# Graph attention over eight heads and its last layers: heads in pairs side by side in the array's columns, transposed output

## The diff under test

`gat_phase` and `mlp_phase` become one function. Heads are taken in pairs. The scale of a neighbour (`amp`) goes into Wh ahead of the matmuls, in small ScalarE operations, so that the tile `prob` is one VectorE operation, max with a scalar and then product with the edges, on the row `source` itself. For each chunk of 512 columns the two heads of a pair write to PSUM partitions 0 to 63 and 64 to 127 of the same bank, in separate matmuls of 64 weight columns each. The softmax sums come from matmuls of their own (`add_up`), whose weights are one column of `amp` repeated 32 times and whose outputs lie at partitions 0, 32, 64 and 96. Three pairs of `prob` tiles are in use instead of two tiles. The sums are inverted by way of DRAM, spread over 64 partitions each, and multiplied in; the output stays transposed (features on partitions), as the first dense layer reads it. The fourth pair is done in two halves of 1024 rows, and the dense layers follow in an order in which the first two groups of 512 rows go ahead of the others. Lines starting with a blank are unchanged; the two old functions, shown above, are removed.

```diff
-        enc = hold("enc", [P, NT, D])
-        with ExitStack() as scope:
-            sb = lambda n, s, d=F32: scope.enter_context(nc.sbuf_tensor(n, s, d))
-            Wh = sb("Wh", [P, NT, HEADS, HID + 1])
-            dst, dst_low, dst_neg = (sb(n, [P, NT, HEADS]) for n in ("dst", "dst_low", "dst_neg"))
-            src_bias = sb("src_bias", [P, HEADS])
-            heads_phase(nc, io, Wh, dst, dst_low, dst_neg, src_bias, ident, x2_dram, l2_dram, x3_dram, src_dram, tiled)
-            gat_phase(nc, ident, Wh, edge, dst, dst_low, dst_neg, src_bias, enc, src_dram)
-        mlp_phase(nc, io, enc, ident, x3_dram, out, tiled)
+        Wh = hold("Wh", [P, HEADS, NT, HID])
+        amp, reach = hold("amp", [P, NT, HEADS]), hold("reach", [P, NT, HEADS])
+        src_bias = hold("src_bias", [P, HEADS])
+        heads_phase(nc, io, Wh, amp, reach, src_bias, ident, x2_dram, l2_dram, x3_dram, src_dram, tiled)
+        gat_mlp_phase(nc, io, Wh, edge, amp, reach, src_bias, src_dram, x3_dram, out, tiled)
...
+AMP_SHIFT, REACH_SHIFT = 30.0, 66.0
...
-            chain.last_of([nc.vector.tensor_tensor(dst[:, i, :], dst[:, i, :], top_all[:], ALU.subtract) for i in range(NT)])
-            chain(nc.vector.tensor_scalar(dst_low[:], dst[:], SLOPE, -SHIFT, ALU.mult, ALU.add))
-            chain(nc.vector.tensor_scalar(dst[:], dst[:], SHIFT, None, ALU.add))
-            chain(nc.vector.tensor_scalar(src_bias[:], top_all[:], 1 - SLOPE, -2 * SHIFT, ALU.mult, ALU.add))
+            chain(nc.vector.tensor_tensor(dst[:], dst[:], top_all[:].unsqueeze(1).broadcast_to([P, NT, HEADS]), ALU.subtract))
+            chain.last_of([nc.vector.tensor_scalar(amp[:], dst[:], AMP_SHIFT, None, ALU.add),
+                           nc.vector.tensor_scalar(reach[:], dst[:], SLOPE - 1, -REACH_SHIFT, ALU.mult, ALU.add),
+                           nc.vector.tensor_scalar(src_bias[:], top_all[:], 1 - SLOPE, -REACH_SHIFT, ALU.mult, ALU.add)])
             dve.sem_inc(bias_done, 1)
-            dve.wait_ge(s_emptied, N // 512 + 2)
-            chain(nc.vector.tensor_scalar(dst_neg[:], dst_low[:], -1.0, None, ALU.mult))
...
-                    nc.scalar.copy(Wh[:, i, :, 0:HID], psM[i % 2][:, :].rearrange("p (h d) -> p h d", h=HEADS)).then_inc(m_emptied, 1)
+                    nc.scalar.copy(Wh[:, :, i, :], psM[i % 2][:, :].rearrange("p (h d) -> p h d", h=HEADS)).then_inc(m_emptied, 1)
...
-            for t in (dst, dst_low):
+            for t in (amp, reach):
                 nc.scalar.activation(t[:], t[:], ACT.Exp).then_inc(s_emptied, 1)
...
-def gat_phase(nc, ident, Wh, edge, dst, dst_low, dst_neg, src_bias, enc, src_dram):
-def mlp_phase(nc, io, enc, ident, x3_dram, out, tiled):
...
+def gat_mlp_phase(nc, io, Wh, edge, amp, reach, src_bias, src_dram, x3_dram, out, tiled):
+    _, HEADS, NT, HID = Wh.shape
+    N = edge.shape[2]
+    D, C = HEADS * HID, 512
+    KT, T, PAIRS = D // P, 4, HEADS // 2
+    passes = [(p, 0, N) for p in range(PAIRS - 1)] + [(PAIRS - 1, 0, N // 2), (PAIRS - 1, N // 2, N)]
+    Q, LAST = len(passes), len(passes) - 1
+    chunks = [(hi - lo) // C for _, lo, hi in passes]
+    first_use = [sum(chunks[:q]) for q in range(Q)]
+    ACC_USES = sum(chunks)
+    RING, DEEP = 6, 3
...
+        source = sb("source", [P, 2, 2, N])
+        prob = sb("prob", [P, 2 * DEEP, N])
+        encT, low, spread = sb("encT", [P, PAIRS, N]), sb("low", [P, N]), sb("spread", [P, N])
+        sums_sb, inv_sb = sb("sums_sb", [P, 2, C]), sb("inv_sb", [P, 2 * N // P])
+        b1, b2, b3 = sb("b1", [P, 2]), sb("b2", [P, 1]), sb("b3", [P, 2])
+        acc = [scope.enter_context(nc.psum_tensor(f"e_acc{b}", [P, C], F32)) for b in range(RING)]
+        psS = [scope.enter_context(nc.psum_tensor(f"e_psS{b}", [P, C], F32)) for b in range(2)]
...
+        layer_room = prob[:, DEEP:2 * DEEP, :].rearrange("p s n -> p (s n)")
...
+        x_room = Wh[:, 0:HEADS - 2, :, :].rearrange("p h n d -> p (h n d)")
+        X_BUFS = 3
...
+        order = [("1", 0), ("1", 1), ("2", 0), ("2", 1), ("3", 0), ("3", 1), ("4", 0), ("1", 2), ("4", 1), ("1", 3),
+                 ("2", 2), ("2", 3), ("3", 2), ("3", 3), ("4", 2), ("4", 3)]
...
+            def turn_sums(q):
+                n = chunks[q]
+                for b in range(banks[q]):
+                    sp.wait_ge(s_emptied, first_bank[q] + b + 1)
+                    there = (sums_dram[q][b].rearrange("(c n) -> c n", n=C) if banks[q] == 2 else
+                             sums_dram[q].rearrange("e (c n) -> (e c) n", n=C))
+                    sp.dma_start(there, sums_sb[0:P:32, b, :]).then_inc(sums_out, 16)
+                sp.wait_ge(sums_out, 16 * (first_bank[q] + banks[q]))
+                wide = 2 * n * C // P
+                flat = lambda ap: ap.rearrange("e (r w) -> (e r) w", w=wide)
+                sp.dma_start(inv_sb[:, 0:wide], flat(sums_dram[q])).then_inc(sums_in, 16)
+                sp.wait_ge(inv_done, q + 1)
+                sp.dma_start(flat(inv_dram[q]), inv_sb[:, 0:wide]).then_inc(inv_out, 16)
+                sp.wait_ge(inv_out, 16 * (q + 1))
+                if q:
+                    sp.wait_ge(scaled, first_piece[q])
+                for e in range(2):
+                    sp.dma_start(spread[e * HID:(e + 1) * HID, 0:n * C], inv_dram[q][e].partition_broadcast(HID)).then_inc(spread_in, 16)
...
+            def raise_source(p):
+                act.wait_ge(src_in[p % 2], 32 * (p // 2 + 1))
+                for e in range(2):
+                    row = source[:, p % 2, e, :]
+                    nc.scalar.activation(row, row, ACT.Exp, scale=1 - SLOPE,
+                                         bias=src_bias[:, 2 * p + e:2 * p + e + 1]).then_inc(src_ready, 1)
+            def scale_heads(p):
                 for j in range(NT):
+                    for h in (2 * p, 2 * p + 1):
+                        nc.scalar.activation(Wh[:, h, j, :], Wh[:, h, j, :], ACT.Copy, scale=amp[:, j, h:h + 1]).then_inc(wh_scaled, 1)
+            def empty(q):
+                p, lo, _ = passes[q]
+                for b in range(banks[q]):
+                    act.wait_ge(s_filled, 4 * (first_bank[q] + b + 1))
+                    if q:
+                        act.wait_ge(sums_out, 16 * first_bank[q])
+                    nc.scalar.copy(sums_sb[:, b, :], psS[(first_bank[q] + b) % 2][:, :]).then_inc(s_emptied, 1)
+                for c in range(chunks[q]):
+                    use = first_use[q] + c
+                    act.wait_ge(acc_filled, 2 * (use + 1) - q - (c + 1 == chunks[q]))
+                    if c + 1 == chunks[q]:
+                        act.wait_ge(prob_used, NT * (q + 1))
+                    nc.scalar.copy(encT[:, p, lo + c * C:lo + (c + 1) * C], acc[use % RING][:, :]).then_inc(acc_emptied, 1)
+            def elu(q):
+                p = passes[q][0]
+                for n, (lo, hi) in enumerate(pieces[q]):
+                    k = first_piece[q] + n
+                    act.wait_ge(scaled, k + 1)
+                    if q:
+                        act.wait_ge(enc_done, first_piece[q])
+                    nc.scalar.activation(low[:, lo:hi], encT[:, p, lo:hi], ACT.Relu, scale=-1.0).then_inc(neg_done, 1)
+                    act.wait_ge(neg_done, k + 1)
+                    nc.scalar.activation(low[:, lo:hi], low[:, lo:hi], ACT.Exp, scale=-1.0).then_inc(low_done, 1)
+            raise_source(0)
+            scale_heads(0)
+            raise_source(1)
+            scale_heads(1)
+            for q in range(Q):
+                empty(q)
+                elu(q)
+                if q + 2 < PAIRS:
+                    raise_source(q + 2)
+                    scale_heads(q + 2)
...
+            def invert(q):
+                wide = 2 * chunks[q] * C // P
+                dve.wait_ge(sums_in, 16 * (q + 1))
+                nc.vector.reciprocal(inv_sb[:, 0:wide], inv_sb[:, 0:wide]).then_inc(inv_done, 1)
+            def normalise(q):
+                p, first, _ = passes[q]
+                dve.wait_ge(spread_in, 32 * (q + 1))
+                dve.wait_ge(acc_emptied, first_use[q] + chunks[q])
+                for lo, hi in pieces[q]:
+                    nc.vector.tensor_tensor(encT[:, p, lo:hi], encT[:, p, lo:hi], spread[:, lo - first:hi - first],
+                                            ALU.mult).then_inc(scaled, 1)
+            def finish_elu(q):
+                p = passes[q][0]
+                for n, (lo, hi) in enumerate(pieces[q]):
+                    dve.wait_ge(low_done, first_piece[q] + n + 1)
+                    nc.vector.scalar_tensor_tensor(out=encT[:, p, lo:hi], in0=low[:, lo:hi], scalar=1.0, in1=encT[:, p, lo:hi],
+                                                   op0=ALU.subtract, op1=ALU.max).then_inc(enc_done, 1)
+            for q in range(Q):
+                p, lo, hi = passes[q]
                 for j in range(NT):
+                    n = q * NT + j
+                    for e in range(2):
+                        h = 2 * p + e
+                        if j == 0:
```

(253 more changed lines are left out.)

127 lines of the change are left out of this document (removed).

## What the kernel has to compute

```python
def _L3_gnn_ref(x, adj, W, a1, a2, W1, b1, W2, b2, W3, b3, W4, b4):
    Wh = jnp.einsum('nf,hfd->hnd', x, W)                    # 8 heads, 2048 x 64
    e_src = jnp.einsum('hnd,hd->hn', Wh, a1)
    e_dst = jnp.einsum('hnd,hd->hn', Wh, a2)
    e = jax.nn.leaky_relu(e_src[:, :, None] + e_dst[:, None, :], 0.2)
    e = jnp.where(adj[None] > 0, e, NEG)
    att = jax.nn.softmax(e, axis=-1)
    h = jnp.einsum('hnm,hmd->hnd', att, Wh)
    h = jax.nn.elu(h)
    enc = jnp.transpose(h, (1, 0, 2)).reshape(x.shape[0], -1)
    out = jax.nn.relu(enc @ W1.T + b1)                      # 512 -> 256
    out = jax.nn.relu(out @ W2.T + b2)                      # 256 -> 128
    out = jax.nn.relu(out @ W3.T + b3)                      # 128 -> 256
    return out @ W4.T + b4                                  # 256 -> 512
...
h = jnp.maximum(_layernorm(x, axis=-1), 0.0)
x = x + _L3_gnn_ref(h, adj, ...)
```

## The kernel as it stood

| | |
|---|---|
| time, median of 3 runs (lowest to highest) | 3290.28 us (3289.78 to 3291.56) |
| profiled execution: span | 3294.6 us |
| TensorE matmul busy, share of the span | 2843.2 us, 86% |
| VectorE busy, share of the span | 2212.9 us, 67% |
| ScalarE busy, share of the span | 1738.1 us, 53% |
| mean granted TensorE clock | 0.924 of full speed |

### Its profile

The page is one execution under the profiler, slowest core; times in us unless marked ns, Lnnn a source line. Parts: engine busy times, 40 slices in busy tenths (PEclk is TensorE's granted clock), DMA queues, the critical chain, the costliest instruction groups (busy, mean ns, idle before and its releaser), DMA issues. The chain is left out here.

```text
span 3294.6 us, 22818 instructions
## 1 busy us (share of the span) xinstructions
PE 2843.2 (86%) x7232; PEld 1229.3 (37%) x7232; DVE 2212.9 (67%) x2949; ACT 1738.1 (53%) x2391; POOL 25.1 (1%) x41
## 2 busy tenths in 40 slices
PE   5497899997788879989887789999999579999977
PEld 2133444443343334444333334444444233333323
DVE  5599898999934998989998244123223566666642
ACT  2687778777644867878767111111112136666632
POOL 0000000000000000000000000000000000000000
PEclk9598999999897889999898889999999789999989
DMA  3321011100002111101000221122233410000011
GB/s 144 150 70 50 26 33 31 35 26 7 7 13 101 48 42 31 39 27 39 18 20 13 68 95 51 64 84 95 77 115 102 182 42 13 26 13 26 0 57 65
DMA packets 120749, 176.61 MB, mean 54 GB/s; under 512 B 9144, under 2 KB 75576, under 8 KB 115512
## 3 DMA queue, kind: packets, MB, share of 16 engines
q1 hardware_dynamic: 120640, 175.23, 16.0%
HBM read 141.58 MB, written 33.62 MB: 53 GB/s over the span
## 5 line engine op out<-in xcount | busy, mean ns | idle before, releaser
L446 DVE SCALAR_TENSOR_TENSOR g_junk<-g_prob,g_trial 128x2048 uint8<-128x2048 f32 x504 | 1172.2, 2351 | 11.9
L662 PE MATMUL g_psum<-feat,g_PT 128*128 128x512 f32 x1024 | 492.3, 632 | 55.7 <-ACT g_PT L497 55.7
L1495 PE MATMUL e_acc<-e_prob,Wh 128*65 128x512 f32 x1024 | 444.3, 595 | 20.1 <-DVE e_prob L1471 14.8
L638 PE MATMUL g_psum<-feat,g_adj_T 128*128 128x512 f32 x1024 | 448.8, 596 | 0.0
L1471 DVE SCALAR_TENSOR_TENSOR e_prob<-e_above,dst_low,edge 128x2048 f32<-128x2048 f32 x128 | 300.8, 2351 | 151.6 <-PE e_acc L1495 142.0
L1444 ACT ACTIVATE e_above<-e_source,dst_neg,dst 128x2048 f32<-128x2048 f32 x128 | 267.3, 2095 | 140.8 <-DVE e_prob L1471 140.5
L519 ACT ACTIVATE g_junk_act<-g_prob,g_neg_trial 128x2048 uint8<-128x2048 f32 x168 | 336.4, 2002 | 5.4
L518 ACT ACTIVATE g_junk_act<-g_prob,g_neg_trial 128x2048 uint8<-128x2048 f32 x168 | 336.9, 2006 | 2.5
L662 PEld LDWEIGHTS g_psum<-feat,g_PT 128*128 128x128 f32 x1024 | 199.3, 202 | 284.5 <-issue 219.6
L638 PEld LDWEIGHTS g_psum<-feat,g_adj_T 128*128 128x128 f32 x1024 | 197.2, 193 | 250.6 <-issue 248.9
L1495 PEld LDWEIGHTS e_acc<-e_prob,Wh 128*65 128x65 f32 x1024 | 140.5, 138 | 317.8 <-issue 295.6
(11 more groups left out here) (184 smaller groups left out, 2698.0 us busy)
## 6 DMA issues: line engine op xcount, KB each, us to landing
g_adj_T<-in_adj_t_dram SPq DMA_DIRECT2D x256, 128.0 KB, 2.3
a_adj_rows<-in_adj_dram SPq DMA_DIRECT2D x16, 1024.0 KB, 8.9
t_adj_rows<-in_adj_dram SPq DMA_DIRECT2D x16, 1024.0 KB, 8.2
t_adj_T<-in_adj_t_dram SPq DMA_DIRECT2D x16, 1024.0 KB, 6.0
y_scratch<-g_y_row SPq DMA_DIRECT2D x32, 256.0 KB, 2.0
e_source<-src SPq DMA_DIRECT2D x8, 1024.0 KB, 4.7
a_xin<-in_x_dram SPq DMA_DIRECT2D x4, 1024.0 KB, 9.4
g_u<-in_l_u_dram SPq DMA_DIRECT2D x4, 1024.0 KB, 11.9
```

Source lines behind the costliest of these rows:

```text
L446: link(nc.vector.scalar_tensor_tensor(out=junk[:, t % 2, :], in0=prob[:, slot, :], scalar=trial[:, t:t + 1], in1=prob[:, slot, :], op0=ALU ...
L638: mm = nc.tensor.matmul(ps[:, :], adj_T[:, n % RING, jj, :], Xf[:, j, :], start=False, stop=(j == NT - 1))
L662: mm = nc.tensor.matmul(ps[:, :], PT[:, nPT % 2, n * P:(n + 1) * P], Xa[:, j, :], start=(j == 0), stop=(j == NT - 1))
L1495: mm = nc.tensor.matmul(acc[:, c * 512:(c + 1) * 512], Wh[:, j, h, :], prob[:, n % 2, c * 512:(c + 1) * 512], start=(j == 0), stop=(j == N ...
```

## Measured

Run time went down by 5.0%.

| | before | after |
|---|---|---|
| time, median (lowest to highest) | 3290.92 us (3289.78 to 3291.69, 4 runs) | 3125.07 us (3122.74 to 3126.06, 4 runs) |
| profiled execution: span | 3294.6 us | 3124.3 us |
| first to last attention matmul | 455.5 us | 348.5 us |
| end of the last attention matmul to the end of the last addition | 130.5 us | 70.2 us |

The ratio is 0.9497, 95% interval 0.9485 to 0.9508: faster by 165.9 us. The two spans differ by 170.3 us: 107.0 us in the attention, 60.3 us behind it, and 3.1 us because the first attention matmul starts at 2703.1 us, not at 2706.2 us.

The account below looks back on a forecast made before the run. TensorE was taken to bound the attention, unchanged at 440 us; behind it 77 us instead of 130 us, turning and switches cancelling: 3290 - 53 = 3237 us, range 3115 to 3340 us.

Parts of the forecast that it names:

- TensorE bounds the attention, VectorE stays hidden: Attention: TensorE sets the time, 6.9 us per source tile of two heads; VectorE needs 4.7 us; ScalarE's large pass goes.
- Two heads side by side halve the values: Attention, weighted values: a source tile's sixteen records for two heads run two at a time in different columns.
- The sums run only two at a time: Attention, softmax sums: sixteen records per source tile, two at a time; with the values 6.9 us, 440 us in all, as before.
- four sums side by side: Attention, other case: four sums at once, source tile 5.2 us, 110 us less, 3127 us; no separate chance given.
- Switching columns and no turning (transposing) of sums cancel: Dropped turning of sums and added switches between column layouts should about cancel; no size given to either.
- 77 us behind the attention instead of 130 us: Last attention matmul to last addition: 160 records need 69 us, 77 us allowed instead of 130 us, 53 us less.
- The allowance of 8 us for gaps: Behind the attention: the 8 us between the 69 us of records and the 77 us allowed.

## Review

### Why the prediction was right in direction and too small

The measured cause of the gain in the attention is that matmuls in different columns of the array run at the same time: two heads of 64 columns, and four sums of 32 columns. The attention became 107.0 us shorter by it (348.5 instead of 455.5 us); another 60.3 us were gained behind it. With both heads put into the same columns in 14 of 16 source tiles, and nothing else changed, the kernel took 3315.1 us instead of 3125.1 us; that is more than the 3290.9 us of the kernel before. With the sums 64 columns wide, so that two run at a time instead of four, it took 3219.1 us. In these two runs matmuls that share columns also add to the same rows of PSUM. That this is not the limit is seen in the changed kernel itself: it writes the values of four chunks to four banks, and still only two records run side by side.

Forecast were 3237 us, a gain of 53 us, all of it behind the attention; measured were 3125.07 us, a gain of 165.9 us. The direction was right for a reason that held; the larger part of the gain comes from the attention, which was put down as unchanged.

- *TensorE bounds the attention, VectorE stays hidden.* Right. TensorE was busy for 345 of the 348.5 us from the first to the last attention matmul. VectorE had 309 us of work, as before, and stayed hidden but for 3.8 us in the first half of the last pair. The saved ScalarE pass was off the path.
- *Two heads side by side halve the values.* Right: 32 records took 7.02 us for two source tiles, and 13.88 us with both heads in the same columns. The Trainium skill, TensorEngine Tiling (Array Packing), Key Properties, says that different tiles can execute in parallel; these two numbers agree.
- *The sums run only two at a time, because records start in program order and a matmul's second record waits for its first.* This step failed, and it is nearly the whole miss. The 32 sum records of two source tiles took 3.57 us, not 6.9 us. Four records start together, and the next four 0.43 us later. A second record may well wait for its first, as assumed; what did not hold is the program order across columns. When the sums were written so that neighbours share columns, they still took 3.61 us: each group of columns worked through its own matmuls, whatever stood between them. One source tile of a pair of heads, forecast at 6.9 us as before, therefore took 10.59 / 2 = 5.3 us, and the attention became 107.0 us shorter instead of 0 us. The alternative that the prediction did price, four sums side by side with 3127 us, is what happened.
- *Switching columns and no turning (transposing) of sums cancel.* About right. A switch between 64 and 32 columns costs some 0.15 us (7.02 against 6.87 us for the same 32 records), twice for two source tiles. With 80 switches in the attention that is an estimated 12 us, against 9.6 us of turning matmuls in the kernel before.
- *77 us behind the attention instead of 130 us.* Right in mechanism, with the gain put a little too small: it took 70.2 us, so the gain was 60.3 us instead of 53 us. The allowance of 8 us for gaps was not needed: 69.2 of the 70.2 us are matmuls. Of the 60.3 us, 38.4 us are idle time (39.4 to 1.0 us), 10.9 us the transposes, and some 9 us the 160 dense records themselves (79.1 to 70.4 us), in a stretch whose mean granted clock was 0.86 before and is 1.00 now; the last head's turning of sums (1.5 us) is most of the rest. With the last pair of heads in a single pass a gap of 12.5 us came back, the granted clock in it was 0.68 of full speed in the mean, so partly the lower of its two levels (1.2 and 2.4 GHz) after TensorE had stopped, but the attention ended 9.4 us earlier, and the kernel lost 7.5 us only: of the 60.3 us gained here 15.4 us hang on the early half. The longest idle time before, 15.6 us, hung on weights and biases whose loads were issued only behind the attention; ScalarE waited 12.7 us for them. How much the layer order and the wider prefetch of weights and rows earned apart was not tried.

The range, 3115 to 3340 us, held the time only because the four-wide case had been counted into it; of the two cases the wrong one had been taken as the likelier.

### What to carry to other kernels

When an fp32 matmul uses 64 weight columns or fewer, place its output at another partition group and run as many matmuls as fit side by side; here 2048 records kept TensorE busy for 345 us, the time that some 800 take one behind the other at 0.43 us. Price such a plan by column groups, 2 for 64 and 4 for 32, and not by the order of the instructions, which made no difference in the one other order that was tried. Then look at what carried extra columns for nothing: here the sums lost the free 65th column and cost 118.5 us of TensorE, which four-wide packing kept below the 213 us saved on the values (444.3 to 231.7 us).

### What the runs showed of the hardware

Four fp32 sums of 32 columns ran side by side through both of their records: 32 records took 3.57 us. Their weight loads come four in a slot and stay hidden: the records follow every 0.43 us, as in the kernel before. In the timeline of the changed kernel one slot of the sums is 0.13 us of loads and 0.30 us without:

```profile
2826.35 0.13 PEld L1645 LDWEIGHTS e_psS<-e_prob,amp 128*32 128x32 f32 x4 [0.30 <-issue]
2826.78 0.13 PEld L1645 LDWEIGHTS e_psS<-e_prob,amp 128*32 128x32 f32 x4 [0.30 <-issue]
```

With the eight sums of a source tile written so that each pair of neighbours goes to the same 32 columns, matmuls in free columns started ahead of one written before them. The 32 records of two source tiles took 3.61 us; with starts in strict program order each pair would have needed two times 0.43 us, and the eight pairs 6.9 us. The Trainium skill, TensorE: Matmul & The Clock Gate, Part 3 (Packing small matmuls), says that matmuls start and end in program order. For starts in different columns this run differs, and the measurement decides; of ends it says nothing.
